# Attention stages in halves of four heads per lane, with direct maxima, single banks in rotation, and a Tanh in the second router

## The diff under test

The difference trick goes: no difference of inputs, no difference stacks, no pass of positive parts; all three stages reduce scores directly. Each stage runs in two halves of four heads per lane, each half with its own maxima, split, turn, transfer, exponentials, values and division. Scores of one head go to one bank, banks 0, 1 and 3 in rotation; the exponential takes one bank at a time; bank 2 holds the values of both halves in turn. The exponential no longer waits for both lanes' stacks, and the second probability buffer lies elsewhere in the arena. Some semaphores that a memset raised after a wait go, and the waits are put on the banks. The second router works out its two weights as (1 + tanh((p - p')/2))/2 in place of exponential, sum and reciprocal. All the turn tables are written anew.

```diff
     def attention(causal):
-        stacks = [("stack" if causal else "stack_diff", a2) for a2 in range(LANE_PAIRS)]
-        largest = [("row_max" if causal else "row_max_diff", (a2, causal)) for a2 in range(LANE_PAIRS)]
-        part = stacks[:2] + [largest[0], stacks[2], largest[1], ("max_split", (0, causal)), stacks[3], largest[2]]
-        part += [("max_rows_first", 0), largest[3], ("max_split", (1, causal)), ("max_rows", 1)]
-        kinds = ("attend_first", "attend_turn2")
-        part += [(kinds[q], (q, causal)) for q in range(LANE_QUADS)]
-        return part + [("attended", causal)]
+        stacks = [("stack", a2) for a2 in range(LANE_PAIRS)]
+        largest = [("row_max", (a2, causal)) for a2 in range(LANE_PAIRS)]
+        quads = [[("max_split", (q, causal)), ("max_rows", q)] for q in range(LANE_QUADS)]
+        attend = [[("attend", (q, causal)), ("attended", (q, causal))] for q in range(LANE_QUADS)]
+        part = stacks[:2] + largest[:2] + quads[0] + stacks[2:] + attend[0]
+        return part + largest[2:] + quads[1] + attend[1]
...
+        head_probs = lambda s, kt, k, n: ar(s, (ATT["PROBS"], MOE1["H"])[kt % 2] + T * k, n)
+        head_bank = lambda i: ((0, 1, 3)[i % 3], i // 3)
...
         def attend_t(c, s, arg):
...
-                    c.wait_free(1, 2 * kt + two)
-                    for par in range(2):
-                        last = pe.matmul(bank(s, par)[:, 0:T - q0], k_stack(s)[half(par), a2, kt * P:(kt + 1) * P],
-                                         q_stack(s)[half(par), a2, q0:T], start=True, stop=not causal)
+                    for b, j in where:
+                        c.wait_free(b, j)
+                    ins = [pe.matmul(bank(s, b)[:, 0:T - q0], k_stack(s)[half(par), a2, kt * P:(kt + 1) * P],
+                                     q_stack(s)[half(par), a2, q0:T], start=True, stop=not causal)
+                           for par, (b, _) in enumerate(where)]
...
+        def attend_s(c, s, arg):
+            q, causal = arg
+            for i in range(4 * NT):
+                kt, k = i // 4, i % 4
+                n = T - query_tiles(causal, kt)
+                b, j = head_bank(i)
+                yield
+                a.wait_ge(c.filled(b), c.fill(b, j))
+                if k == 0 and kt >= 2:
+                    a.wait_ge(c.sem("multiplied"), c.nth("multiplied", kt - 1))
+                elif q and i == 0:
+                    a.wait_ge(c.sem("multiplied"), c.past("multiplied"))
+                a.activation(head_probs(s, kt, k, n), bank(s, b)[:, 0:n], ACT.Exp, scale=SCORE_SCALE).then_inc(c.drains(b), 1)
...
-        def row_max_diff_s(c, s, arg):
-            for qt in QUERY_ORDER:
-                k = qt % 2
-                yield
-                a.wait_ge(c.filled(2 * k + 1), c.fill(2 * k + 1, qt // 2))
-                a.activation(risen(s, k), both_banks(s, k, TD), ACT.Relu).then_inc(c.raises("risen"), 1)
...
         def router_v(c, s, b, again):
...
+            if again:
+                yield from c.after(v.tensor_scalar(sel, sel, 1.5, 0.5, ALU.is_lt, ALU.mult))
+                yield from c.after(v.tensor_tensor(wt, p, sel, ALU.mult))
+                yield from c.after(v.tensor_reduce(whole(s), wt, AXX, ALU.add))
+                v.tensor_tensor(wt, p, per_expert(whole(s)), ALU.subtract).then_inc(c.raises("weighed"), 1)
+                yield
+                v.wait_ge(c.sem("shared"), c.nth("shared"))
+                v.scalar_tensor_tensor(wt, wt, 1.0, sel, ALU.add, ALU.mult).then_inc(c.raises("weighed"), 1)
+                return
...
-                a.activation(weight(s), weight(s), ACT.Exp).then_inc(c.raises("exped"), 1)
+                a.activation(weight(s), weight(s), ACT.Tanh).then_inc(c.raises("shared"), 1)
```

More of the change, by code:

```diff
@@ L127 @@
     "ret_out": {"context": 1, "bank2": 1, "bank3": 1},
-    "attn_in": {"q_parts": 3, "k_parts": 3, "x_diff": 1, "ones": 1, "diff_parts": 3, "bank0": 1, "bank1": 1, "bank2": 1, "bank3": 1},
+    "attn_in": {"q_parts": 3, "k_parts": 3, "ones": 1, "bank0": 1, "bank1": 1, "bank2": 1},
     "lat_in": {"ones": 1, "table": 32, "rotated": 2, "activated": 2, "q_parts": 3, "k_parts": 3, "bank0": 2, "bank1": 2,
@@ L157 @@
[L157 to L160, removed]
@@ L1333, in project_t @@
             yield
-            for k in (c.lanes() if steps[c.pos - 1][0] == "attended" else [c]):
-                pe.wait_ge(k.sem("context"), k.past("context"))
+            kind = steps[c.pos - 1][0]
+            if kind == "ret_out":
+                pe.wait_ge(c.sem("context"), c.past("context"))
+            elif kind == "linear":
+                pe.wait_ge(c.drained(0), c.fill_past(0))
+            else:
+                for k in c.lanes():
+                    pe.wait_ge(k.drained(2), k.fill_past(2))
             c.wait_free(2)
@@ L1773, in row_max_t @@
                 if i < 2:
-                    stacks_ready(c, i == 0 and a2 < LANE_PAIRS - 1)
+                    stacks_ready(c, i == 0 and a2 == 0)
                     c.wait_free(2 * k)
@@ L1844, in max_split_v @@
                 v.wait_ge(c.drained(b), c.fill_past(b))
-            if causal is False:
-                yield from c.after(v.tensor_scalar(mine, mine, -1.0, None, ALU.mult))
             (yield from split3(c, mine, [max_parts(s, q)[:, :, :, k, :] for k in range(3)],
@@ L1887, in attend_t @@
                     a2 = 2 * q + two
+                    where = [head_bank(4 * kt + 2 * two + par) for par in range(2)]
                     yield
                     if kt == 0 and two == 0:
-                        pe.wait_ge(c.sem(f"max_stacked{q}"), c.past(f"max_stacked{q}"))
-                    c.wait_free(1, 2 * kt + two)
-                    for par in range(2):
-                        last = pe.matmul(bank(s, par)[:, 0:T - q0], k_stack(s)[half(par), a2, kt * P:(kt + 1) * P],
-                                         q_stack(s)[half(par), a2, q0:T], start=True, stop=not causal)
@@ L1895, in attend_t @@
-                    if causal:
-                        for par in range(2):
-                            last = pe.matmul(bank(s, par)[:, 0:P], identb[:, :], mask_kb[:, :], start=False, stop=True)
-                    last.then_inc(c.fills(1), 1)
-                    if two:
-                        if kt:
-                            yield from quad_values(c, s, q, kt - 1, causal)
-                        elif q:
-                            yield from quad_values(c, s, q - 1, NT - 1, causal)
-                        if kt == NT - 1 and q:
-                            yield from turn_group(c, s, q - 1)
+                        pe.wait_ge(c.sem("max_stacked"), c.past("max_stacked"))
@@ new lines, in attend_t @@
+                        stacks_ready(c, 0)
+                    for b, j in where:
[3 more added lines that the diff above has]
+                           for par, (b, _) in enumerate(where)]
+                    if causal:
+                        ins = [pe.matmul(bank(s, b)[:, 0:P], identb[:, :], mask_kb[:, :], start=False, stop=True) for b, _ in where]
@@ L1907, in quad_values @@
+                    for (b, _), matmul in zip(where, ins):
+                        matmul.then_inc(c.fills(b), 1)
+                    if two and kt:
+                        yield from quad_values(c, s, q, kt - 1, causal)
         def quad_values(c, s, q, kt, causal):
-            b = 2 + q % 2
+            b, j = head_bank(4 * kt + 3)
             yield
-            pe.wait_ge(c.drained(1), c.fill(1, 2 * kt + 1) if steps[c.pos][1] == (q, causal) else c.fill_past(1))
+            pe.wait_ge(c.drained(b), c.fill(b, j) if kt < NT - 1 else c.fill_past(b))
@@ L1912, in quad_values @@
             if kt == 0:
-                c.wait_free(b)
+                c.wait_free(2)
             q0 = query_tiles(causal, kt)
@@ L1916, in quad_values, with attended_t @@
             for k in range(4):
-                last = pe.matmul(bank(s, b)[32 * k:32 * k + HD + 1, q0:T], vaug(of)[:, tile, s * LANE_HEADS + 4 * q + k, :],
-                                 quad_probs(s, kt, k // 2, T - q0)[:, k % 2, :], start=kt == 0, stop=kt == NT - 1,
+                last = pe.matmul(bank(s, 2)[32 * k:32 * k + HD + 1, q0:T], vaug(of)[:, tile, s * LANE_HEADS + 4 * q + k, :],
+                                 head_probs(s, kt, k, T - q0), start=kt == 0, stop=kt == NT - 1,
                                  skip_group_check=True)
             last.then_inc(c.raises("multiplied"), 1)
-        def turn_group(c, s, q):
+        def attend_s(c, s, arg):
[11 more added lines that the diff above has]
+                a.activation(head_probs(s, kt, k, n), bank(s, b)[:, 0:n], ACT.Exp, scale=SCORE_SCALE).then_inc(c.drains(b), 1)
+        def attended_t(c, s, arg):
+            q, causal = arg
+            yield from quad_values(c, s, q, NT - 1, causal)
             yield
@@ L1943, in divide_v @@
             v.tensor_tensor(context[:, :, at:at + 32].rearrange("p t (h d) -> p t h d", h=4),
```

(37 more changed lines are left out.)

183 lines of the change are left out of this document (56 added, 127 removed).

## The computation

```python
def _L1_ffn_ref(x, ...):                 # runs twice; 16 heads of 8 features
    scores = jnp.einsum('bhqd,bhkd->bhqk', q, k) / jnp.sqrt(jnp.float32(HD))
    attn_w = jax.nn.softmax(scores, axis=-1)
    ctx = jnp.einsum('bhqk,bhkd->bhqd', attn_w, v)
    ...
    out1 = _layernorm(x + ctx @ Wo + bo, ln1_g, ln1_b)
    router_probs = jax.nn.softmax(out1 @ Wr, axis=-1)
    top_g, top_i = jax.lax.top_k(router_probs, 2)
    top_g = jax.nn.softmax(top_g, axis=-1)
    ...                                  # 8 experts with exact gelu, weighed by top_g
def _L1_attn_b_ref(x, ...):              # runs between the two
    ...
    scores = jnp.where(causal[None, None], -jnp.inf, scores)
    attn = jax.nn.softmax(scores, axis=-1)
    out = jnp.einsum('bhqk,bhkd->bhqd', attn, v)
    return out.reshape(b, s, E) @ wo + bo
```

## The kernel as it stood

| | us |
|---|---|
| Median of 3 runs (787.07 to 789.44) | 788.97 |
| The profiled execution's own time | 792.28 |
| Its span on the slowest core (core 6) | 790.5 |
| Spans of the eight cores | 784.9 to 790.5 |
| Busy on the slowest core: PE, DVE, ACT, POOL | 626.8, 452.4, 437.8, 123.1 |

### Profiler output for the unedited kernel

How to read it: one execution, slowest core, us unless ns; L and a number is a source line. 1 busy time by engine, 2 the same in 40 slices (tenths; PEclk the granted TensorE clock), 3 DMA queues, 4 the chain that set the end, 5 groups by cost and what they waited for, 6 DMA issues and landing times.

```text
span 790.5 us, 11939 instructions; the slowest of 8 cores (784.9 to 790.5 us)
## 1 busy us (share of the span) xinstructions
PE 626.8 (79%) x4080; PEld 421.7 (53%) x4080; DVE 452.4 (57%) x1496; ACT 437.8 (55%) x847; POOL 123.1 (16%) x102
## 2 busy tenths in 40 slices
PE   4687876767995699794876869997889787786997
PEld 2166765743774367573641127995532363115996
DVE  2952977878675877877675033118880379205214
ACT  3668999811651165231558857442127467894652
POOL 1710988922000000000000000001000000000000
PEclk9865999997896999796885998999967999798999
DMA  9920694400000000100000000000000000000000
GB/s 283 310 57 27 89 93 103 90 2 0 1 0 1 1 1 1 28 2 0 2 1 4 1 0 1 1 1 27 1 3 2 1 2 1 3 1 0 2 0 15
DMA packets 8371, 22.91 MB, mean 29 GB/s; under 512 B 936, under 2 KB 3384, under 8 KB 7928
## 3 DMA queue, kind: packets, MB, share of 16 engines
q1 hardware_dynamic: 6888, 10.11, 7.5%
q10 hardware_dynamic: 1424, 12.04, 4.7%
HBM read 21.60 MB, written 0.39 MB: 28 GB/s over the span
## 4 chain that ended last, share of the span: by engine, by line
PE 49%; DVE 18%; ACT 10%; issue 8%; POOL 8%; DMA 5%; ACTq 0%; DVEq 0%; SPq 0%; POOLq 0%
PE bank L2081 7%; PE bank L2068 7%; PE bank L1470 6%; POOL arena L811 6%; PE bank L1917 5%; ACT arena L1966 4%; DMA arena<-rows_dram 4%; PE bank L1204 3%; PE bank L1214 3%; DVE arena L1829 3%; PE bank L1893 2%; DVE arena L1178 2%; DVE arena L1792 2%; DVE small L436 1%; PE bank L1811 1%
## 5 line engine op out<-in xcount | busy, mean ns | idle before, releaser
L454 POOL TENSOR_TENSOR small<-small,mhalf 128x2 f32<-128x2 f32 x30 | 21.3, 713 | 590.2 <-DVE small L441 590.1
L1966 ACT ACTIVATE arena<-bank 128x1024 f32<-128x1024 f32 (+3 forms) x96 | 83.0, 923 | 15.2 <-PE bank L1897 8.6
L2097 ACT ACTIVATE arena<-bank,weights 128x256 f32<-128x256 f32 x128 | 56.7, 475 | 46.5 <-PE bank L2068 45.9
L811 POOL TENSOR_TENSOR arena<-arena 128x1024 f32<-128x1024 f32 x32 | 74.7, 2364 | 42.8 <-DVE arena L804 37.2
L804 DVE TENSOR_TENSOR_SCAN arena<-arena,bank 128x1024 f32<-128x1024 f32 x32 | 71.1, 2271 | 12.2 <-PE bank L751 10.9
L2068 PE MATMUL bank<-arena,weights 128*128 128x256 f32 x256 | 70.8, 406 | 1.4 <-ACT arena L2097 1.4
L2081 PEld LDWEIGHTS bank<-weights,arena 128*128 128x128 f32 x512 | 65.7, 191 | 4.0 <-issue 0.8
L1470 PE MATMUL bank<-arena,weights 128*128 128x256 bf16 (+1 forms) x480 | 61.3, 286 | 7.5 <-issue 3.0
L2081 PE MATMUL bank<-weights,arena 128*128 128x128 f32 x512 | 66.5, 274 | 0.6 <-DVE arena L2111 0.6
L2111 DVE SCALAR_TENSOR_TENSOR arena<-bank,arena 128x128 f32<-128x128 f32 x64 | 19.5, 346 | 80.7 <-PE bank L2081 80.6
L1941 DVE RECIPROCAL arena<-bank 128x16 f32<-128x16 f32 x12 | 3.1, 255 | 105.5 <-PE bank L1926 105.5
(11 more groups left out here) (324 smaller groups left out, 1194.6 us busy)
## 6 DMA issues: line engine op xcount, KB each, us to landing
arena<-rows_dram SPq DMA_DIRECT2D x32, 256.0 KB, 4.8
weights<-in_wts ACTq DMA_DIRECT2D x1, 6612.0 KB, 33.9
consts<-in_consts ACTq DMA_DIRECT2D x1, 1256.5 KB, 16.3
weights<-in_wts ACTq DMA_DIRECT2D x1, 1032.0 KB, 13.5
arena<-in_tables SPq DMA_DIRECT2D x8, 128.0 KB, 2.2
weights<-in_wts ACTq DMA_DIRECT2D x1, 960.0 KB, 10.5
rows<-in_rows ACTq DMA_DIRECT2D x1, 896.0 KB, 37.0
weights<-in_wts ACTq DMA_DIRECT2D x1, 609.0 KB, 7.5
```

Of the source, the lines that this page charges most:

```text
L811: g.tensor_tensor(BX(s, n), BX(s, n), CB(s, n).unsqueeze(1).to_broadcast([P, 2, T]), ALU.mult).then_inc(c.raises("state_c"), 1)
L1966: a.activation(quad_probs(s, kt, two, n), both_banks(s, 0, n), ACT.Exp, scale=SCORE_SCALE).then_inc(c.drains(1), 1)
L2097: a.activation(h1(s, e, j), lane_bank(s, j % 2), ACT.Gelu, bias=w("be1", e * 4 + j, 1)).then_inc(c.drains(j % 2), 1)
```

## Expected

Attention stages were taken as serial blocks, maxima bound by DVE, exponentials by ACT. Overlap, table loads and a leaner input step together gave -20 us, reordering and TensorE contention took back some 10: 779 us, 80% between 763 and 796.

## On the chip

Run time went up by 3.4%.

| | before | after |
|---|---|---|
| Median of 4 runs, us | 789.21 (787.07 to 792.79) | 816.83 (813.83 to 820.77) |
| Ratio, with its 95% interval | | 1.0339 (1.0306 to 1.0372) |
| Span of the slowest core, profiled execution | 790.5 | 818.9 |

The changed kernel is 27.6 us slower.

The account below looks back on a forecast made before the run.

Parts of the forecast that it names:

- Each stage is two blocks in series, DVE for the maxima and ACT for the exponentials: Three attention stages before the change: all maxima, then all exponentials; third stage 70.6 us, causal at least 62 us.
- Direct maxima and single exponentials are dearer on both engines: Attention stages: one 1.216 us reduction replaces two fused 0.42 us ones; two 0.596 us exponentials replace one of 1.028 us.
- four hand-overs of 4 to 5 us each: Non-causal attention stage: 48 us of blocks plus four hand-overs gives about 67 us, 4 us less per stage.
- The causal stage about 54 us, 8 us less: Causal attention stage: about a third less of both maxima and exponentials, so about 54 us, 8 us less.
- Tanh shares Gelu's table: Expert stages with the second router: the 1.28 us table reload and the one back go, counted 1 us each.
- The leaner input step, 1 us each time: Input step without the difference trick: 1 us saved each time.
- Other reordering and contention takes back some 10: Other reordering, and contention on TensorE serving both blocks at once, takes back some 10 of the 20 us gained.
- The way to a slower time that the prediction named: Attention: exposed 8 us hand-overs, TensorE delays, non-causal stage 80 us, causal gains nothing, near 806 us; any slower result 0.24.

## Afterwards

### Why the prediction was wrong

The forecast was 779 us, a gain of 10; the kernel took 816.83 us, 27.6 us more than before (ratio 1.0339, 1.0306 to 1.0372).

**The main cause.** The change gives up cheap maxima for an order whose overlap does not pay for them: between maxima and exponentials that order has hand-overs of 7 to 16 us, where 4 to 5 were forecast. Taking the difference trick out of the kernel before, with its order kept, cost 15.2 us (806.6 beside 791.4 us): the three attention stages together grew from 280.7 to 296.7 us. The halves then won back 6.2 us in the two non-causal stages and lost 9.0 us in the causal one, whose maxima were direct all along and where there was no dearer part to hide; so the three stages end at 299.5 us. That makes 18.8 of the 22.8 us by which the median core came later. Put otherwise, with the same direct maxima the new order is no shorter than the old one (299.5 beside 296.7 us), and the 15 us stayed. The other large item is 5.4 us in the scan stage, whose code did not change.

**Each stage is two blocks in series, DVE for the maxima and ACT for the exponentials: right.** With direct maxima in the old order DVE stood idle 1.5 us in all ahead of 72 wide reductions, and each block of maxima grew by 9.5 to 11 us.

**Direct maxima and single exponentials are dearer on both engines: right in sign, wrong in both sizes.** The prices were worked out from single durations, and operations in a row overlap. Two exponentials of one bank take 1.09 us and not 2 x 0.596, so splitting the exponentials in the kernel before cost 2.5 to 4 us in all. A reduction took 1.216 us, as forecast, but it starts every 1.13 us in a row where a fused pair came every 0.69: DVE's work on the maxima of a non-causal stage rose from 23 to 37 us on core 1, twice what the forecast's durations give.

**The step that failed: four hand-overs of 4 to 5 us each.** A hand-over is what lies between two blocks of a half: split, turn and transfer of the maxima ahead of the exponentials, or gather, turn and division behind them. The forecast laid a non-causal stage out as one lane doing eight reductions (9.7 us) and sixteen exponentials (9.5 us) twice in series, the other lane one block behind, "9.7 + 2 x 19.2 = 48 us", and four hand-overs: about 67 us. In the third stage of an ordinary core (core 1 after the change) the chain took 81.3 us. Piece by piece, with 4.7 us for each hand-over of the forecast:

| piece | forecast | measured |
|---|---|---|
| first lane's first maxima | 9.7 | 9.4 |
| hand-over to its first exponential | 4.7 | 9.5 |
| sixteen exponentials | 9.5 | 11.8 |
| gather, turn and division | 4.7 | 4.1 |
| its second maxima | 9.7 | 11.5 |
| hand-over to their first exponential | 4.7 | 6.9 |
| sixteen exponentials | 9.5 | 11.3 |
| gather, turn and division | 4.7 | 3.0 |
| the other lane, behind it | 9.7 | 13.7 |
| sum | 66.9 | 81.2 |

It is the hand-over from maxima to exponentials that was sized too small, and not in this stage alone. On core 1, for the four halves of each stage in the order of their exponentials, in us:

| stage | last reduction to first exponential | last exponential to division |
|---|---|---|
| first attention | 9.7, 11.2, 7.0, 9.5 | 4.2, 3.3, 4.3, 3.0 |
| causal attention | 13.5, 16.0, 8.7, 10.4 | 3.4, 3.4, 4.8, 2.4 |
| third attention | 9.5, 8.8, 6.9, 8.5 | 4.1, 3.1, 3.0, 3.1 |

The second of each row lies in part under the other lane's exponentials. In the kernel before, on the same core, the first exponential of a stage came at most 1.7 us after the stage's last reduction (in the third stage 0.3 us ahead of its end): a lane's first hand-over lay inside the block of maxima.

A hand-over is not only its own operations: the engines work through a fixed order. On TensorE the building of the next stacks and the other lane's products for maxima, paced by DVE, stand ahead of the scores that the hand-over is for; in the third stage the maxima were turned at 660.6 us and the first scores came at 667.6. The landing of the transfer does not show in the trace, but in the last hand-over of that stage the scores came 2.4 us after its second transfer had been issued (712.35 and 714.75 us). If a transfer takes no longer elsewhere, the first one, issued at 662.56, had landed by 665, which leaves an estimated 2.6 us or more to TensorE's order. That this order makes the longer hand-overs is read from the timelines; no run moved those products alone.

The blocks of exponentials took 11.3 and 11.8 us instead of 9.5, as ACT waited for scores (16.2 us in this stage in all, the ends of hand-overs included, where it had waited 5.2). How much of that the values product makes stays open: with three quarters of most values products cut away the changed kernel took 818.67 us, no less than without the cut, but at a granted clock of 0.67 to 0.71 in this stage, where it had 0.81 to 0.84 on seven of eight cores.

Over the whole of the first two stages the granted clock was the same before and after (0.81 to 0.84 and then 0.82 to 0.85 in the first attention; 0.83 to 0.86 and then, on seven cores, 0.84 to 0.87 in the causal one), so a lower clock is not the plain cause there; within the causal stage's first hand-over it was 0.50 (565 to 573 us on core 1), and what that adds is not shown. In the third stage the clock was between 0.86 and 0.91 before and between 0.81 and 0.84 after on seven cores; what that makes of the stage's 9.5 us is not shown either.

Two runs on the changed kernel bear on the overlap. Taking the maxima over 412 of 512 columns removed 13 us of DVE work in the two non-causal stages and brought only about 4 us (814.73 us, ratio 1.0291), so DVE is mostly hidden in the halves, as meant. (It took back less than half of the price of direct maxima, so it does not tell what the trick would do in this order.) Undoing the halves, with direct maxima and single banks kept, was 8 us slower still (826.97 us, ratio 1.0441): against that order the overlap is real, and too small.

**The causal stage about 54 us, 8 us less: wrong in sign.** It was the same sum with a third of both blocks taken off, though 32 + 4 x 4.7 gives 51 and not 54. From the first reduction to the last division core 1 took 75.0 us instead of 65.1, and the stage grew from 95.3 to 103.8 us. With the halves undone it took 98.8 us, so 5.0 us of the 8.5 are the halves'; the other 3.5 stay open.

**One stage taken for two.** The sum took the third stage's 70.6 us for both non-causal stages. In the first one the same stretch took 76.3 us before and 81.0 us after on core 1; a shorter input step gave most of that back.

**Tanh shares Gelu's table: right, and small.** The experts with that router took 62.0 instead of 63.9 us in their first stage and the same in their second. Table loads between 380 and 760 us, on core 1, after (count, busy us, mean ns):

```profile
L1997 ACT ACT_TABLE_LOAD x3 | 3.8, 1283 | 0.1
```

and before:

```profile
L2097 ACT ACT_TABLE_LOAD x5 | 6.4, 1283 | 0.1
...
L1115 ACT ACT_TABLE_LOAD x2 | 2.6, 1283 | 0.0
```

Four loads of 1.283 us are gone, and the Tanh has none of its own. The page "ScalarE: Activation LUTs" of the Trainium skill, section "Table sets: the hidden batching unit", lists tanh with the sets of exp and sigmoid; in these traces it also runs behind Gelu without a load (a Gelu at 477.7 us, the Tanh at 479.5 on core 1).

**The leaner input step, 1 us each time: right, and more.** On core 1 the time from the stage's normalization to its first reduction fell from 16.5 to 12.8 us in the first attention and from 14.4 to 12.8 in the third.

**"Other reordering and contention takes back some 10": too small, and partly in the wrong place.** The 5.4 us in the scan were not thought of. With that stage's turn tables put back the kernel took 819.23 us (ratio 1.0319, 1.0260 to 1.0377), no different, so their cause stays open.

The way to a slower time that the prediction named, exposed hand-overs of 8 us and a causal stage without gain, near 806 us, had the right mechanism and was still 11 us too small: the causal stage did not stay equal but lost 8.5 us, and the scan lost its 5.4.

### What to carry to other kernels

Splitting a two-block stage to overlap one lane's first block with the other's second doubles the hand-overs and brings them into the open; price each from the fixed order of every engine it crosses, with what stands ahead of it in that queue, and not from its own operations. Price operations by how often they start in a row, not by single durations. Count what the overlap can hide at all (here at most the non-causal maxima) and ask what it does in a stage where there is nothing dear to hide. Where a trick on the bounding engine is given up for an overlap, try both parts alone first: here giving up the trick cost 15.2 us by itself, and the overlap did not pay that back.

### What the runs showed of the hardware

Less work on TensorE went with a lower clock, in both kernels. With three quarters of most values products taken away, the mean granted clock of the cores fell from about 0.86 to about 0.81 over the changed kernel, which gained nothing, and from 0.87 to 0.85 over the kernel before, which gained some 6 us.

Operations in a row overlap on DVE too: a fused add and maximum of 0.420 us starts every 0.345 us, a reduction of 1.216 us every 1.13.

The same program can be granted two clocks in the same stage. These are windows at the end of the causal stage after the change, core 1:

```profile
606.00:616.00 10.00, 8.44 (x44) 2.35 (x42) 4.50 (x9) 4.36 (x9) 0.00 (x0) 0.50 0.00 1
616.00:626.00 10.00, 7.66 (x76) 2.82 (x72) 0.88 (x3) 6.51 (x17) 0.00 (x0) 0.99 0.01 2
626.00:636.00 10.00, 6.42 (x54) 3.60 (x54) 2.46 (x11) 3.45 (x11) 0.00 (x0) 0.86 0.00 0
```

and core 7, the slowest:

```profile
606.00:616.00 10.00, 7.54 (x44) 2.63 (x43) 6.68 (x12) 3.22 (x7) 0.00 (x0) 0.56 0.01 2
616.00:626.00 10.00, 9.11 (x58) 2.02 (x56) 0.00 (x0) 4.58 (x15) 0.00 (x0) 0.50 0.01 3
626.00:636.00 10.00, 8.64 (x44) 2.41 (x44) 0.88 (x3) 5.17 (x13) 0.00 (x0) 0.50 0.00 0
```

On core 1 the clock came back to full speed with the last blocks of exponentials, on core 7 it stayed at the lower level, 1.2 GHz. Core 7 took 111.2 us for that stage and core 1 103.7 us; this makes most of the difference between their spans, 818.9 and 806.7 us. Before the change all cores had 0.81 to 0.83 in the bulk of that stage (540 to 622 us), and their spans lay within 6 us. Of the four executions after the change two had such a core (818.9 and 818.0 us, at 0.840 and 0.833 over the span), and in the other two the slowest core took 812 us; the median of 816.83 us lies between. Why core 7 stayed low and core 1 did not, in the same program, the records do not show; the metric takes the slowest core.
